# Four graph layers on eight cores: the three dense gathers in plain float32 instead of split float32r

### Which function is being tuned?

```python
h = relu(layernorm(x))                       # layer 0
agg = epsilon * h + adj @ h
h = silu(rmsnorm(agg @ W1 + b1, rms_weight)) # 512 wide
x = x + h @ W2 + b2
h = relu(layernorm(x))                       # layer 1
y = layernorm(h) * ln_gamma + ln_beta
x = x + h + relu((adj @ y) @ W_rel + b_rel + y @ W_root)
h = relu(layernorm(x))                       # layer 2
x = x + adj @ (h @ weight) + bias
h = relu(layernorm(x))                       # layer 3: 5 GRU steps
A = (adj != 0)
s = h
for l in range(5):
    s = gru(A.T @ (s @ weight[l]), s)
x = x + s * nodemask
```

### Which lines change?

`adjT_hi`, `adjT_lo`, `fn_hi` and `fn_lo` go, with all pieces that made them. Each gather block is one float32 product that reads the transferred adjacency and the norm's output. `hid` and `rows` get buffers of their own, so the row transfers no longer wait for the adjacency split. The bias and affine rows are moved to 128-partition buffers whose other rows are zero, are transferred from ScalarE's queue after a clearing, and are spread by products of 128 rows and not of one; they stand ahead of the first gather, behind 8 more warm-up products. The third gather's rectification becomes a piece of its own, in place. The order lists of all engines are changed, those of the GRU steps too.

```diff
@@ orders (their first parts)
 SP_ORDER = [
-    "x 0, x 1, lines 0, cols 0 0, cols 0 1, cols 0 2, cols 0 3, lines 1, columns, cols 0 4, cols 0 5",
+    "x 0, cols 0 0, x 1, cols 0 1, cols 0 2, cols 0 3, cols 0 4, cols 0 5, weights 0, cols 0 6",
...
 PE_ORDER = [
-    "warm 14, gather 0 0 0, spread 0, spread 1, spread 2, gather 0 0 1, eps 0 0, eps 0 1",
-    "gather 0 0 2, b1 0, b1 1, b1 2, gather 0 0 3, gather 0 1 0, mlp1 0, mlp1 1, eps 1 0, eps 1 1",
-    "mlp1 2, gather 0 1 1, b1 3, b1 4, hidT 0, hidT 1, gather 0 1 2, gather 0 1 3, mlp1 3, b1 5",
+    "warm 14, more 8, spread 0, spread 1, spread 2, gather 0 0 0, gather 0 0 1, eps 0 0, eps 0 1",
+    "gather 0 0 2, gather 0 0 3, gather 0 1 0, eps 1 0, b1 0, b1 1, eps 1 1, b1 2, mlp1 0, mlp1 1",
+    "mlp1 2, gather 0 1 1, gather 0 1 2, gather 0 1 3, b1 3, hidT 0, hidT 1, mlp1 3, b1 4, mlp1 4",
...
@@ buffers
-        adjT_hi = sb("adjT_hi", [P, KT, N], F32R)
-        adjT_lo = sb("adjT_lo", [P, KT, N], F32R)
-        fn_hi = sb("fn_hi", [P, 2, KT, D], F32R)
-        fn_lo = sb("fn_lo", [P, 2, KT, D], F32R)
-        ones = sb("ones", [1, P], F32)
+        ones_f32 = sb("ones_f32", [P, P], F32)
-        hid = adj_raw[:, 0]
-        rows = adj_raw[:, 1].rearrange("p (r a) n -> p r (a n)", a=2)
+        hid = sb("hid", [P, KT, H], F32)
+        rows = sb("rows", [P, KT // 2, N], F32)
@@ TensorE
             def keep_warm(n):
                 for _ in range(n):
-                    pe.matmul(MLP2[0][:, 0:P], ident[:, :], ident[:, :], start=True, stop=True)
+                    pe.matmul(GATHER[0][:, 0:P], ident[:, :], ident[:, :], start=True, stop=True)
             def spread(k):
-                    pe.matmul(TURN[0][:, :], ones[:, :], b1_rms_line[:, 0:H], start=True, stop=True
+                    pe.matmul(TURN[0][:, :], ones_f32[:, :], b1_rms_line[:, 0:H], start=True, stop=True
...
             def gather(layer, c, q):
-                k = layer % 2
-                pe.wait_ge(fn_hi_done[layer], q + 1)
-                if layer == 0:
-                    wait_blocks(pe, adj_hi_done, c, 2 * q + 1)
-                elif q == 0:
+                if layer == 2:
+                    pe.wait_ge(relu_done, q + 1)
+                else:
+                    pe.wait_ge(normed[(0, 2)[layer]], q + 1)
+                if layer and q == 0:
                     pe.wait_ge(ag_lo_done[layer - 1][c], 1)
                 for m in part_tiles(q):
-                    pe.matmul(GATHER[c][:, :], fn_hi[:, k, m, :], adjT_hi[:, m, half(c)],
-                              start=(m == 0), stop=False)
-                pe.wait_ge(fn_lo_done[layer], q + 1)
-                for m in part_tiles(q):
-                    pe.matmul(GATHER[c][:, :], fn_lo[:, k, m, :], adjT_hi[:, m, half(c)],
-                              start=False, stop=False)
-                if layer == 0:
-                    wait_blocks(pe, adj_lo_done, c, 2 * q + 1)
-                for m in part_tiles(q):
-                    last = pe.matmul(GATHER[c][:, :], fn_hi[:, k, m, :], adjT_lo[:, m, half(c)],
-                                     start=False, stop=(m == KT - 1))
+                    if layer == 0:
+                        pe.wait_ge(adj_in[c * KT + m], 16)
+                    last = pe.matmul(GATHER[c][:, :], (cb, inner, cb)[layer][:, m, :], adj_raw[:, c, m, :],
+                                     start=(m == 0), stop=(m == KT - 1))
@@ ScalarE
+            def load_lines():
+                act.wait_ge(lines_cleared, 2)
+                act.dma_start(b1_rms_line[0:1, :], t_in["lines"][:, 0:2 * H]).then_inc(b1_rms_in, 16)
+                act.dma_start(affine_line[0:1, :], t_in["lines"][:, 2 * H:2 * H + 3 * D]
+                              ).then_inc(affine_in, 16)
-            def adj_hi(c, m):
-                act.wait_ge(adj_in[c * KT + m], 16)
-                act.activation(adjT_hi[:, m, half(c)], adj_raw[:, c, m, :], ACT.Copy
-                               ).then_inc(adj_hi_done[0], 1)
-            def input_hi(layer, p):
-                j, src, func = ((0, cb, ACT.Copy), (2, inner, ACT.Copy), (3, cb, ACT.Relu))[layer]
-                act.wait_ge(normed[j], p + 1)
-                act.activation(fn_hi[:, layer % 2, part(p), :], src[:, part(p), :], func
-                               ).then_inc(fn_hi_done[layer], 1)
+            def input_relu(p):
+                act.wait_ge(normed[3], p + 1)
+                act.activation(cb[:, part(p), :], cb[:, part(p), :], ACT.Relu).then_inc(relu_done, 1)
@@ VectorE, GpSimd: adj_lo (both), adj_hi (GpSimd) and input_lo (VectorE) removed
```

More of the change, by code:

```diff
@@ L31 @@
 SP_ORDER = [
[4 rows of a table removed]
[4 rows of a table added]
 ]
 PE_ORDER = [
[17 rows of a table removed]
[17 rows of a table added]
 ]
 ACT_ORDER = [
[11 rows of a table removed]
+    "lines, table 0, epsilon, norm 0 0, bias, norm 0 1, norm 0 2, weights 0, norm 0 3, gather 0 0",
+    "rmsrows, affine, square 0, square 1, square 2, weights 1, silu 0, silu 1, weights 2, silu 2",
[7 rows of a table added]
     "n 2 0, r 2 1, z 2 1, 1-z 2 1, hT 2 0, n 2 1, hT 2 1, agg 3 0, agg 3 1, r 3 0, z 3 0, 1-z 3 0",
     "n 3 0, r 3 1, hT 3 0, z 3 1, 1-z 3 1, n 3 1, hT 3 1, agg 4 0, agg 4 1, r 4 0, z 4 0, 1-z 4 0",
[1 row of a table removed]
[1 row of a table added]
 ]
 DVE_ORDER = [
[23 rows of a table removed]
[20 rows of a table added]
 ]
 POOL_ORDER = [
[8 rows of a table removed]
[7 rows of a table added]
 ]
-ON_POOL = (1, 4, 9, 11, 13,)
 def graph_layers(nc, t_in, out):
@@ L201, in graph_layers @@
         eps_ident = gn_lo[:, :, :].rearrange("p t d -> p (t d)").bitcast(F32)[:, 0:P]
-        b1_rms_line = ca[0:1, :, :].rearrange("p t d -> p (t d)")
-        affine_line = h[0:1, 0:3 * D]
+        b1_rms_line = ca[:, :, :].rearrange("p t d -> p (t d)")
+        affine_line = h[:, 0:3 * D]
         convT = hid[:, 0:NC, :].rearrange("p c n -> p (c n)")
@@ L273, in graph_layers @@
         affine_in = sem("affine_in")
+        lines_cleared = sem("lines_cleared")
         ones_done = sem("ones_done")
@@ L296, in graph_layers @@
         fold_lo_done = sem("fold_lo_done")
-        adj_hi_done = (sem("adj_hi_done"), sem("adj_hi_pool_done"))
-        adj_lo_done = (sem("adj_lo_done"), sem("adj_lo_pool_done"))
         edges_done = sem("edges_done")
@@ L310, in graph_layers @@
         skip_added = sem("skip_added")
-        fn_hi_done = [sem(f"fn_hi_done{i}") for i in range(3)]
-        fn_lo_done = [sem(f"fn_lo_done{i}") for i in range(3)]
+        relu_done = sem("relu_done")
         ag_done = [[sem(f"ag_done{i}{c}") for c in range(NC)] for i in range(3)]
@@ L372, in run @@
                 stages[name](*map(int, numbers))
-        def split_before(c, m, on_pool):
-            return sum((b in ON_POOL) == on_pool for b in range(c * KT + m + 1))
-        def wait_blocks(engine, piece, c, m):
-            for done, on_pool in zip(piece, (False, True)):
-                if split_before(c, m, on_pool):
-                    engine.wait_ge(done, split_before(c, m, on_pool))
         WEIGHTS = ((O_W1, H), (O_W2, HB * D), (O_REL, 3 * D), (O_HH, G3))
@@ L400, in load_rows @@
             def load_rows(t):
-                if t < ROWS:
-                    wait_blocks(sp, adj_lo_done, 1, 2 * t + 1)
-                else:
+                if t >= ROWS:
                     sp.wait_ge(edges_done, t - ROWS + 1)
@@ L410, in load_columns @@
                 sp.dma_start(cols[:, 0:16], t_in["columns"]).then_inc(columns_in, 16)
-            def load_lines(k):
-                if k == 0:
-                    sp.dma_start(b1_rms_line, t_in["lines"][:, 0:2 * H]).then_inc(b1_rms_in, 16)
-                else:
-                    sp.dma_start(affine_line, t_in["lines"][:, 2 * H:2 * H + 3 * D]
-                                 ).then_inc(affine_in, 16)
             def store(c, q=None):
@@ L429, in _ @@
             run(SP_ORDER, {"x": load_x, "cols": load_cols, "rows": load_rows,
-                           "store": store, "columns": load_columns, "lines": load_lines,
+                           "store": store, "columns": load_columns,
                            "weights": load_weights})
@@ L459, in spread @@
                     pe.wait_ge(b1_rms_in, 16)
-                    pe.matmul(TURN[0][:, :], ones[:, :], b1_rms_line[:, 0:H], start=True, stop=True
+                    pe.matmul(TURN[0][:, :], ones_f32[:, :], b1_rms_line[:, 0:H], start=True, stop=True
                               ).then_inc(lines_spread, 1)
                 elif k == 1:
-                    pe.matmul(TURN[1][:, :], ones[:, :], b1_rms_line[:, H:2 * H], start=True, stop=True
+                    pe.matmul(TURN[1][:, :], ones_f32[:, :], b1_rms_line[:, H:2 * H], start=True, stop=True
                               ).then_inc(lines_spread, 1)
@@ L466, in spread @@
                     pe.wait_ge(affine_in, 16)
-                    pe.matmul(MLP2[0][:, 0:3 * D], ones[:, :], affine_line, start=True, stop=True
```

(41 more changed lines are left out.)

### Where does the old version spend its time?

How to read it: one execution, slowest core, us unless ns; L and a number is a source line. 1 busy time by engine, 2 the same in 40 slices (tenths; PEclk the granted TensorE clock), 3 DMA queues, 4 the chain that set the end, 5 groups by cost and what they waited for, 6 DMA issues and landing times.

```text
span 176.4 us, 2427 instructions; the slowest of 8 cores (171.9 to 176.4 us)
## 1 busy us (share of the span) xinstructions
PE 163.1 (92%) x764; PEld 115.9 (66%) x764; DVE 117.7 (67%) x300; ACT 86.0 (49%) x164; POOL 73.0 (41%) x97
## 2 busy tenths in 40 slices
PE   6679999999979999999999999999999999999951
PEld 6543888879867876778555855684577547664830
DVE  1667736898999989996984664476156624742584
ACT  3387607979856535121514751465246326631840
POOL 1397843824335405610854274045405621550220
PEclk9955589999999999999999999999999999999996
DMA  2999953163000052030000000000000000000003
GB/s 74 287 296 268 364 230 106 49 215 113 0 4 0 0 160 82 0 123 0 0 0 0 0 4 0 0 0 0 4 2 0 2 0 0 0 4 0 0 0 119
DMA packets 5056, 11.04 MB, mean 63 GB/s; under 512 B 818, under 2 KB 1203, under 8 KB 5044
## 3 DMA queue, kind: packets, MB, share of 16 engines
q1 hardware_dynamic: 4900, 10.89, 19.0%
q10 hardware_dynamic: 144, 0.00, 0.0%
HBM read 10.37 MB, written 0.52 MB: 62 GB/s over the span
## 4 chain that ended last, share of the span: by engine, by line
PE 68%; DVE 11%; ACT 7%; POOL 4%; issue 4%; DMA 3%; SPq 1%; DVEq 0%; ACTq 0%; POOLq 0%
PE bank L622 16%; PE bank L443 7%; PE bank L439 7%; PE bank L440 7%; PE bank L496 6%; PE bank L491 5%; PE bank L487 5%; PE bank L447 4%; DMA adj_raw<-in_adjT 3%; DVE gru_work L1087 2%; DVE h L1095 2%; DVE adjT_lo L990 2%; PE bank L476 1%; ACT gru_work L840 1%; ACT gru_work L834 1%
## 5 line engine op out<-in xcount | busy, mean ns | idle before, releaser
L1202 POOL TENSOR_TENSOR gru_work<-gru_work,h 128x512 f32<-128x512 f32 x10 | 12.8, 1282 | 35.0 <-ACT gru_work L828 34.9
L1168 POOL TENSOR_TENSOR rstd<-vareps,neghalf 128x2 f32<-128x2 f32 x20 | 14.6, 741 | 29.4 <-DVE vareps L934 18.6
L622 PE MATMUL bank<-edges,gn_hi 128*128 128x512 fp8e4 x80 | 20.5, 379 | 0.3
L622 PE MATMUL bank<-edges,gn_lo 128*128 128x512 fp8e4 x80 | 20.5, 379 | 0.0
L487 PE MATMUL bank<-adjT_hi,fn_hi 128*128 128x512 f32 x48 | 17.2, 441 | 2.2 <-ACT fn_hi L737 2.2
L1062 DVE SCALAR_TENSOR_TENSOR s_lo<-bank,s_hi 128x512 fp32r<-128x512 f32 x10 | 6.9, 690 | 16.1 <-ACT s_hi L808 16.1
L496 PE MATMUL bank<-adjT_lo,fn_hi 128*128 128x512 f32 x48 | 16.0, 417 | 0.6 <-POOL adjT_lo L1159 0.4
L491 PE MATMUL bank<-adjT_hi,fn_lo 128*128 128x512 f32 x48 | 16.1, 419 | 0.4 <-DVE fn_lo L979 0.4
L808 ACT ACTIVATE s_hi<-bank 128x512 fp32r<-128x512 f32 x10 | 6.0, 598 | 17.7 <-PE bank L622 17.7
L622 PEld LDWEIGHTS bank<-edges,gn_lo 128*128 128x128 f16 x80 | 7.8, 98 | 9.4
L622 PEld LDWEIGHTS bank<-edges,gn_hi 128*128 128x128 f16 x80 | 7.2, 97 | 9.8 <-issue 2.6
(11 more groups left out here) (139 smaller groups left out, 388.3 us busy)
## 6 DMA issues: line engine op xcount, KB each, us to landing
adj_raw<-in_adjT SPq DMA_DIRECT2D x16, 256.0 KB, 8.5
adj_raw<-in_adj SPq DMA_DIRECT2D x8, 512.0 KB, 4.0
gru_work<-in_weights SPq DMA_DIRECT2D x1, 704.0 KB, 9.9
xb<-in_x SPq DMA_DIRECT2D x2, 256.0 KB, 4.2
gru_work<-in_weights SPq DMA_DIRECT2D x2, 256.0 KB, 9.2
out<-xb SPq DMA_DIRECT2D x1, 256.0 KB, 2.1
out<-xb SPq DMA_DIRECT2D x2, 128.0 KB, 2.0
gru_work<-in_weights SPq DMA_DIRECT2D x1, 192.0 KB, 9.0
```

Of the source, the lines that this page charges most:

```text
L622: last = pe.matmul(P_S[c][:, :], piece[:, m, :], edges[:, m, half(c)], start=(a == 0 and m == 0 and piece is gn_hi), stop=(a == 1 and m == ...
L1168: pool.tensor_tensor(rstd[j][:, ts], vareps[j][:, ts], neghalf[:, ts], ALU.pow).then_inc(rstd_done[j], 1)
L1202: pool.tensor_tensor(z_t[:, c, :], z_t[:, c, :], h[:, half(c)], ALU.mult).then_inc(old_part_done, 1)
```

### How fast was the old version?

| quantity | before |
|---|---|
| median time | 177.97 us |
| profiled execution, its time | 178.21 us |
| span of the slowest core | 176.4 us (cores 171.9 to 176.4) |
| PE busy | 163.1 us, 92% |
| DVE busy | 117.7 us, 67% |
| ACT busy | 86.0 us, 49% |
| POOL busy | 73.0 us, 41% |
| granted TensorE clock, mean by core | 0.953 to 0.981 |
| HBM read | 10.37 MB |

### Did it help?

The kernel now needs 1.0% less time.

The changed kernel takes 175.97 us (median of 6 runs, 175.69 to 176.71), the kernel before 177.71 us in the same comparison (177.39 to 178.71): a ratio of 0.9898, 95% interval 0.9875 to 0.9922, so 1.7 us or 1.0% faster. The profiled execution took 176.71 us with a span of 174.9 us, against 178.21 and 176.4.

A forecast was written before the change was run, and what follows sets the result against it. The prediction took TensorE to bound all three gathers, and in the first also its clock. Its terms summed as 178.0 - 5.5 + 5.5 - 2.7 = 175.3 us, range 171.5 to 179.5.

The forecast's parts named there:

- The clock stays up: First gather: eight more warm-up products and full-width rows keep 2.4 GHz, ending near 31 us instead of 36.5, 5.5 us less.
- Plain float32 costs 0.87 against 0.70 us a product: Gathers 1 and 2: 32 plain products, each dearer than three split ones, add 5.5 us, nearly all on the path.
- Fewer splits on VectorE and ScalarE between the gathers: Between the gathers: both engines lose eight splits each of about 0.63 us, some of it hidden, 2.7 us less.
- The recurrence only changes order: The recurrence, half of the span, only has its order changed: zero effect on the time.
- The way to the other side: First gather: row transfer lands late, clock falls, plain float32 at 1.2 GHz costs 1.71 us a product; time 181 us.

### Why was the prediction right in its direction and near in its time?

The prediction was 175.3 us, range 171.5 to 179.5; measured were 175.97. Two of its terms cancel (5.5 us won in the first gather, 5.5 lost in the two others), and the runs show both mechanisms, each smaller on the path. That the sum still came out near is in part luck: the relief that it counted for missing splits, 2.7 us, did not come in the two later gathers, and a price 1.7 us too high and a recurrence 1.0 us shorter than it assumed stood in for it. The main cause of the outcome: **holding TensorE's clock at 2.4 GHz through the first gather is the gain, and plain float32 in gathers 1 and 2 eats most of it.** Put into the kernel before alone, the eight more warm-up products and the full-width rows took 3.7 us off (174.39 us); the whole change took only 1.7. That run also moved the rows' transfer to another queue, but on the slowest core before, TensorE stood still for nothing from 12 to 35 us, where the gain lies.

- *The clock stays up, and the first gather ends near 31 us instead of 36.5: 5.5 us less.* Held, on the core it was read from: 36.46 became 31.19 us, and the granted clock reads 1.00 from 8 to 40 us on all eight cores. Some of that is only moved: two bias products and eight transposes, 1.3 us, now stand behind the gather, and gather 1 begins 4.6 us earlier (47.4 for 52.0 us). And the core read was the one whose clock had been low longest. In the same execution another core kept 2.4 GHz until about 15 us and had begun gather 1 at 47.5 us instead of 52.0. That core became 1.5 us *slower* (171.9 to 173.4 us of span). The change levels the cores; the metric sees only the slowest. The Trainium skill, page "TensorE: Matmul & The Clock Gate", section "What's actually happening", says that the throttled state is the default and that activity releases it, in a window which does not restart with the kernel, so that the moment of release varies. By that rule cores that run the same program come to full clock at different times, and the trace agrees: from 4 to 6 us one core of the kernel before put 18 warm-up records through and another 12. That they also lose it at different times is the trace's own: 28 against 42 matmul records from 10 to 22 us on the slowest and the fastest core.
- *Plain float32 costs 0.87 against 0.70 us a product, 5.5 us in gathers 1 and 2, nearly all on the path.* The price was right (24 records in 10.30 us: 0.86), "nearly all on the path" was not. Replacing each plain product by three float32r stand-ins, which read other tables, so that the two gathers are not computed, gave back 3.8 us, not 5.5: 2.3 in gather 1 and 1.5 in gather 2, where TensorE then ran at the pace of the layer's norms. Against the kernel before, the two gathers grew by 4.1 us, gather 1 by 2.9 and gather 2 by 1.2.
- *Fewer splits on VectorE and ScalarE between the gathers: 2.7 us less.* This term was mis-sized, and mostly not there. Its count was high: the prediction took eight splits of about 0.63 us on each engine, but VectorE's took 0.42 us in gather 1 and 0.42 to 0.70 in gather 2, ScalarE's 0.42, and four of ScalarE's stay as rectifications of the same length. And little of it was on the path: with the stand-ins, which cost what the old products cost and need no splits, the two gathers and what lies between took 35.2 us, against 34.9 in the kernel before. In the kernel before TensorE waited 0.4 us for the split of an input in gather 2 and for none in gather 1. From the end of gather 0 to the start of gather 1 it is 16.2 us after 15.6; with 1.3 us of TensorE's work moved into that stretch, at most 0.7 us is relief.
- *The recurrence only changes order: zero.* Failed. On the slowest core it went from 89.5 to 88.5 us; with the GRU orders put back alone the changed kernel took 176.99 us, 1.0 us more by the medians and 0.6 by the ratios to the kernel before. By the traces of all eight cores it is 0.7. A good third or more of the measured 1.7 us hangs on it.
- *The way to the other side, rows landing late and plain products at 1.2 GHz, 181 us.* The rows landed in time (one core of eight waited for them, 0.30 us). With one-row spreads and no added warm-up products the changed kernel took 178.29 us, 2.3 us more and not 6. In six of its ten executions the slowest core had lost clock (0.967 to 0.969 granted, 176.4 to 177.5 us), in the profiled one it had not, and only three of eight cores had. Why so few is open: the unsplit gather begins after a gap of none to 1.5 us behind the warm-up products, the split one after 1.2 to 2.7, but cores with 1.3 and 1.5 us kept the clock and one with 0.44 lost it.

The terms on the slowest core, from its two traces: 4.6 us less to the start of gather 1, 2.9 and 1.2 more in gathers 1 and 2, 1.0 less in the recurrence; together 1.5, as between the spans.

### What carries over to other kernels?

A kernel on eight cores pays for the unluckiest clock: compare the start of each stage over all cores before pricing a stage from the slowest one. Bridging idle time of TensorE with full-width work until its inputs are there was worth 2% here, with splits and orders as they were. A plain float32 product of 512 columns costs more TensorE time than three float32r ones (0.86 against 0.69 us), so it pays only where it takes more waiting away than it adds: gather 1 grew by 2.9 us and gather 2 by 1.2, and of the stretches with gathers only the one up to the start of gather 1 was shorter in the changed kernel than in the split one at full clock (45.9 against 46.8 us on the median core). And count a removed piece only where TensorE waits for it: taking the input splits out of gathers 1 and 2, at an equal price of the products, gave no time back (35.2 us against 34.9).

### What did the runs show of the hardware?

- Eight cores of one execution with the same program lost and regained the clock at different times: two of them dipped twice, one was at 1.2 GHz from about 10 to 23 us. The spans go with it, 171.9 us at a mean granted clock of 0.981 to 176.4 at 0.953.
- In the dense stretches that follow, all eight cores at once, the granted clock stays at 1.00 (from 24 to 160 us, with TensorE's records over 132.5 to 132.6 of 136 us on every core), and a 512-column float32r product takes 0.23 us. The Trainium skill, page "TensorE: Matmul & The Clock Gate", section "Seeing it yourself", warning on the peak-current limiter, says to budget 1.95 GHz once three cores of a die run dense products. This case's traces don't agree: by that rule the 0.23 us product would be an estimated 0.28 us. The measurement decides.
- The granted clock reads 1.00 from the start, but the first warm-up records run at half the pace of the later ones, on every core, and the cores change over at different times. Cores 1 and 4 of the kernel before (records of 128 columns in brackets):

```profile
core 1: us, PE busy (x), PEclk, DMA share, GB/s
2.00:4.00 2.00, 2.00 (x11) 1.00 0.55 143
4.00:6.00 2.00, 2.00 (x18) 1.00 0.83 298
```

```profile
core 4: us, PE busy (x), PEclk, DMA share, GB/s
4.00:6.00 2.00, 2.00 (x12) 1.00 0.83 297
```

What the clock column says before the first fall should be held against such counts.
